# Running sums of eight batches in strips of 32 rows instead of diagonal products

### Which function is being tuned?

```python
x = L0_attn_a_x                                   # (8, 2048, 1024) f32
# first layer, on layernorm(x) over the last axis
Q = x @ Wq; K = x @ Wk; V = x @ Wv                # Wq, Wk, Wv: (1024, 1024)
m = jnp.einsum('btd,bt->td', K, V.sum(axis=-1))   # sum over all 8 batches
s[t] = 0.96875 * s[t-1] + m[t]                    # scan over t from m[1:]
out = S[None] * Q                                 # S: the states, reshaped and transposed
x = x + out
# then: token-routed FFN, a second attention layer with its MLP, the same FFN again
```

### What was edited?

Each tile of 128 rows now holds 32 tokens of four batches, four strips of 32 rows; the host arranges x_all so. A group still has four tiles: in the first group of a step each tile j has the core's own batch in strip j, the second group holds the other four batches. Instead of a diagonal matrix, a tile's weight is a 128x32 matrix (four stacked 32x32 identities scaled by the coefficients), so that one product sums four batches; its 32 output rows go to strip j of the PSUM tile. All 8 tiles go through PE, z is gone, and the mean term is made by the same weights on the column of means. There is one PSUM tile of sums instead of two. ACT takes the statistics of 7 tiles, DVE of 1; normalising the own tile moves from ACT to POOL, in four pieces of 32 rows. The row sums of Wv are made from a transposed Wv: DVE adds pairs of blocks, ACT takes their means, PE sums over the rows by products with ones, whose load has a semaphore of its own; the loads of x no longer wait for Wv. DVE's order of coefficients, copies and dots is new too. The diff leaves out most of the removed lines, which stand in the kernel above.

```diff
         qps = es_ps.enter_context(nc.psum_tensor('qps', [P, D], F32))
...
+        def tile_of(gi, j):
+            return 4 * gi + j
+
+        def wsum_of(gi, j):
+            return wsum[:, (gi % 2 * 4 + j) * QT:(gi % 2 * 4 + j + 1) * QT]
+
+        def bn_tiles(gi):
+            if gi % 2 == 0:
+                return ()
+            return (0,)
...
+            def load_unit(u):
+                k = u % NSLOT
+                s.dma_start(out=ring[:, 2 * k * D:2 * (k + 1) * D].rearrange('p (q d) -> p q d', q=2),
+                            in_=x_all[2 * u:2 * u + 2, :, :].rearrange('q p d -> p q d')).then_inc(sem(f'a_ld{k}'), 16)
+
             for h in range(4):
                 s.dma_start(out=wv32[:, 2 * h * D:2 * (h + 1) * D].rearrange('p (k n) -> p k n', k=2),
                             in_=wD['aWv'].rearrange('(k p) n -> p k n', p=P)[:, 2 * h:2 * h + 2, :]).then_inc(sem(f'a_wv{h}'), 16)
-            s.wait_ge(sem('a_wv1'), at('a_wv1', 16))
             for u in range(NUNIT):
                 if u >= NSLOT:
                     old = u - NSLOT
...
+                    tt, g = old // 4, old % 4 // 2
+                    s.wait_ge(sem('a_ymm'), at('a_ymm', 2 * tt + g + 1))
+                    if g == 0:
+                        s.wait_ge(sem('a_ownln'), at('a_ownln', 2 * tt + old % 2 + 1))
+                load_unit(u)
...
             g.reg_mov(bc_reg, T // 2 - 1)
             g.reg_mov(bc2_reg, T - 1)
             g.reg_mov(bcz_reg, T // 2)
+            g.dma_start(out=cS['ones32'][:, :], in_=cD['ones32']).then_inc(sem('ld_ones'), 16)
             for nm in consts:
-                g.dma_start(out=cS[nm][:, :], in_=cD[nm]).then_inc(sem('ld_c'), 16)
+                if nm != 'ones32':
+                    g.dma_start(out=cS[nm][:, :], in_=cD[nm]).then_inc(sem('ld_c'), 16)
             g.wait_ge(sem('a_wvmm'), at('a_wvmm', 1))
             g.dma_start(out=wq16[:, :].rearrange('p (k n) -> p k n', k=ND),
                         in_=wD['aWq'].rearrange('(k p) n -> p k n', p=P)).then_inc(sem('a_wq'), 16)
+            g.memset(half4[:, :], 0.5)
+            g.drain()
             for gi in range(NGRP):
+                tt = gi // 2
                 g.wait_ge(sem('a_coef'), at('a_coef', gi + 1))
...
+                if gi >= 2:
+                    g.wait_ge(sem('a_ymm'), at('a_ymm', gi - 1))
+                w0 = gi % 2 * 4 * QT
+                g.tensor_tensor(out=wsum[:, w0:w0 + 4 * QT].rearrange('p (j t) -> p j t', j=4),
+                                in0=cS['sum32'][:, :].unsqueeze(1).to_broadcast([P, 4, QT]),
+                                in1=coef[:, 4 * gi:4 * gi + 4].unsqueeze(2).to_broadcast([P, 4, QT]), op=ALU.mult).then_inc(sem('a_diag'), 1)
+                if gi % 2 == 0:
+                    g.tensor_tensor(out=orst[:, QB * tt:QB * (tt + 1)], in0=inv8[:, 4 * gi:4 * gi + 4], in1=half4[:, :], op=ALU.pow)
+                    g.drain()
+                    if tt >= 1:
+                        g.wait_ge(sem('a_owntr'), at('a_owntr', tt))
+                    for j in range(QB):
+                        lanes, n = slice(QT * j, QT * (j + 1)), tile_of(gi, j)
+                        ii = g.tensor_scalar(out=ownln[lanes, :], in0=x_tile(n)[lanes, :], scalar1=mv[lanes, 2 * n:2 * n + 1],
+                                             scalar2=orst[lanes, QB * tt + j:QB * tt + j + 1], op0=ALU.add, op1=ALU.mult)
+                        if j % 2 == 1:
+                            ii.then_inc(sem('a_ownln'), 1)
+                        g.drain()
                 if gi == NGRP - 2:
-                    g.wait_ge(sem('a_ymm'), at('a_ymm', ymm_no(4 * (NT - 2) + 3)))
-                    g.wait_ge(sem('a_z'), at('a_z', NT - 1))
+                    g.wait_ge(sem('a_ymm'), at('a_ymm', 2 * (NT - 2) + 2))
                     g.dma_start(out=wk16[:, :].rearrange('p (k n) -> p k n', k=ND),
                                 in_=wD['aWk'].rearrange('(k p) n -> p k n', p=P)).then_inc(sem('a_wk'), 16)
...
         @blk.scalar
         def attn_a_scalar(s):
 
-            def stats(gi):
-                js = [j for j in range(4) if 4 * (gi % 2) + j not in DVE_STATS]
+            def stats(gi, between=None):
+                js = [j for j in range(4) if j not in bn_tiles(gi)]
                 s.drain()
                 for q, j in enumerate(js):
-                    n = 4 * gi + j
+                    n = tile_of(gi, j)
                     u = unit_of(n)
                     s.wait_ge(sem(f'a_ld{u % NSLOT}'), at(f'a_ld{u % NSLOT}', 16 * (u // NSLOT + 1)))
-                    s.activation(out=scr_s[:, q * D:(q + 1) * D], in_=x_tile(n), func=AF.Identity, scale=1.0 / (32.0 * D),
+                    s.activation(out=scr_s[:, q * D:(q + 1) * D], in_=x_tile(n), func=AF.Identity, scale=-1.0 / D,
                                  accum_out=mv[:, 2 * n:2 * n + 1])
+                if between is not None:
+                    q_evict(between)
                 s.drain()
                 for q, j in enumerate(js):
-                    n = 4 * gi + j
-                    ii = s.activation(out=scr_s[:, q * D:(q + 1) * D], in_=x_tile(n), func=AF.Square, scale=-1.0 / 32.0,
+                    n = tile_of(gi, j)
+                    ii = s.activation(out=scr_s[:, q * D:(q + 1) * D], in_=x_tile(n), func=AF.Square,
                                       bias=mv[:, 2 * n:2 * n + 1], accum_out=mv[:, 2 * n + 1:2 * n + 2])
                 ii.then_inc(sem('a_stat'), 1)
 
...
             def q_evict(tt):
                 s.wait_ge(sem('a_qmm'), at('a_qmm', tt + 1))
...
+                s.activation(out=x_tok[:, tt * D:(tt + 1) * D], in_=qps[:, :], func=AF.Identity, scale=32.0).then_inc(sem('a_qev'), 1)
+
+            for h in range(4):
+                s.wait_ge(sem('a_wvadd'), at('a_wvadd', h + 1))
+                s.activation(out=scr_s[:, h * D:(h + 1) * D], in_=wv32[:, 2 * h * D:(2 * h + 1) * D], func=AF.Identity, scale=-1.0 / D,
+                             accum_out=wvs_col[:, h:h + 1]).then_inc(sem('a_wvrow'), 1)
             for tt in range(NT):
...
+                stats(2 * tt, tt - 2 if tt >= 2 else None)
                 stats(2 * tt + 1)
...
 
         @blk.tensor
         def attn_a_tensor(t):
+            t.wait_ge(sem('ld_ones'), at('ld_ones', 16))
+            for k in range(4):
+                t.wait_ge(sem('a_wvadd'), at('a_wvadd', k + 1))
+                for h in range(2):
+                    t.matmul(qps[:, h * 512:(h + 1) * 512], lhsT=cS['ones32'][:, :],
+                             rhs=wv32[:, 2 * k * D + h * 512:2 * k * D + (h + 1) * 512], start=(k == 0), stop=(k == 3))
+            for k in range(4):
+                t.wait_ge(sem('a_wvrow'), at('a_wvrow', k + 1))
+                ii = t.matmul(mps_sum[:, 0:1], lhsT=cS['ones32'][:, :], rhs=wvs_col[:, k:k + 1], start=(k == 0), stop=(k == 3))
+            ii.then_inc(sem('a_wvmm'), 1)
             t.wait_ge(sem('ld_c'), at('ld_c', total('ld_c')))
...
 
             def y_rows(gi):
...
+                tt, g = gi // 2, gi % 2
+                if g == 0 and tt >= 1:
+                    t.wait_ge(sem('a_ysum'), at('a_ysum', tt))
+                t.wait_ge(sem('a_diag'), at('a_diag', gi + 1))
+                for h in range(2):
+                    for j in range(4):
+                        t.matmul(yps[QT * j:QT * (j + 1), h * 512:(h + 1) * 512], lhsT=wsum_of(gi, j),
+                                 rhs=x_tile(tile_of(gi, j))[:, h * 512:(h + 1) * 512], start=(g == 0), stop=(g == 1))
                 for j in range(4):
...
+                    n = tile_of(gi, j)
+                    ii = t.matmul(mps_sum[QT * j:QT * (j + 1), tt % 2:tt % 2 + 1], lhsT=wsum_of(gi, j),
+                                  rhs=mv[:, 2 * n:2 * n + 1], start=(g == 0), stop=(g == 1))
+                ii.then_inc(sem('a_ymm'), 1)
 
             def own_transpose(tt):
-                t.wait_ge(sem('a_ownln'), at('a_ownln', tt + 1))
...
                 own_transpose(tt - 1)
+                y_transpose(tt - 1)
                 y_rows(2 * tt)
...
 
         @blk.vector
         def attn_a_vector(v):
...
+            for h in range(4):
+                v.wait_ge(sem(f'a_wv{h}'), at(f'a_wv{h}', 16))
+                v.tensor_tensor(out=wv32[:, 2 * h * D:(2 * h + 1) * D], in0=wv32[:, 2 * h * D:(2 * h + 1) * D],
+                                in1=wv32[:, (2 * h + 1) * D:(2 * h + 2) * D], op=ALU.add).then_inc(sem('a_wvadd'), 1)
+
+            def dots(gi, js):
+                for j in js:
+                    n = tile_of(gi, j)
                     u = unit_of(n)
                     v.wait_ge(sem(f'a_ld{u % NSLOT}'), at(f'a_ld{u % NSLOT}', 16 * (u // NSLOT + 1)))
                     v.scalar_tensor_tensor(out=scr_v[:, j % 2 * D:(j % 2 + 1) * D], in0=x_tile(n), scalar=1.0, in1=wvs_bc[:, :],
                                            op0=ALU.mult, op1=ALU.mult, accum_out=dotw[:, n:n + 1])
...
+                    if j in bn_tiles(gi):
```

(117 more changed lines are left out.)

94 lines of the change are left out of this document (13 added, 81 removed).

### What did one profiled run look like?

How to read it: one execution, slowest core, us unless ns; L and a number is a source line. 1 busy time by engine, 2 the same in 40 slices (tenths; PEclk the granted TensorE clock), 3 DMA queues, 4 the chain that set the end, 5 groups by cost and what they waited for, 6 DMA issues and landing times.

```text
span 1770.6 us, 24238 instructions; the slowest of 8 cores (1765.5 to 1770.6 us)
## 1 busy us (share of the span) xinstructions
PE 1611.2 (91%) x8328; PEld 781.4 (44%) x8328; DVE 898.3 (51%) x1749; ACT 739.2 (42%) x1132; POOL 228.5 (13%) x260
## 2 busy tenths in 40 slices
PE   1899999973899998999999999999999999699997
PEld 1344444432544444445554544444444444544443
DVE  4799999698122216746442623742223666421122
ACT  4799999369322124443323312521111224614220
POOL 2222222370210014000000000000010000200002
PEclk9999999995899999999999999999999999699999
DMA  9987876585577958940100011483376000596356
GB/s 270 259 247 228 248 228 214 101 137 147 101 106 104 144 115 172 251 59 1 49 1 24 25 48 48 67 136 48 58 117 111 26 25 38 136 224 94 58 86 95
DMA packets 71654, 205.74 MB, mean 116 GB/s; under 512 B 4288, under 2 KB 6400, under 8 KB 71536
## 3 DMA queue, kind: packets, MB, share of 16 engines
q0 software_dynamic: 40432, 93.83, 33.6%
q1 hardware_dynamic: 31104, 110.38, 20.0%
HBM read 229.09 MB, written 33.82 MB: 148 GB/s over the span
## 4 chain that ended last, share of the span: by engine, by line
PE 68%; ACT 11%; DMA 7%; DVE 3%; issue 3%; ACTq 3%; POOL 2%; DVEq 1%; SPq 1%; POOLq 0%
PE v_h1ps L1279 13%; PE v_h2ps L1296 10%; PE mlp_a L2129 5%; PE mlp_a L2146 5%; ACT scr_s L501 4%; ACT scr_s L496 3%; PE mlp_a L2161 3%; PE ab_bank L1829 3%; PE ab_bank L1822 3%; PE ab_bank L1776 3%; PE ab_bank L1765 3%; PE mlp_r L2161 3%; PE ab_bank L1899 2%; PE ab_bank L1877 2%; DMA ring<-x_all 2%
## 5 line engine op out<-in xcount | busy, mean ns | idle before, releaser
L1279 PE MATMUL v_h1ps<-m_sel_fm,m_w 128*128 128x512 bf16 (+1 forms) x1152 | 228.2, 360 | 4.3 <-DMA m_w<-fW 2.4
L585 PE MATMUL yps<-ring,diag 128*128 128x512 f32 x448 | 202.9, 606 | 28.0 <-POOL diag L447 28.0
L1296 PE MATMUL v_h2ps<-m_w,m_h1q 128*128 128x512 bf16 x1024 | 222.8, 379 | 0.0
L1194 ACT ACTIVATE m_h1q<-v_h1ps,fb_s 128x512 bf16<-128x512 f32 (+1 forms) x144 | 92.0, 640 | 297.5 <-PE v_h1ps L1279 297.4
L1151 DVE SCALAR_TENSOR_TENSOR m_acc<-v_h2ps,w_sel,m_acc 128x512 f32<-128x512 f32 x96 | 71.9, 750 | 247.3 <-PE v_h2ps L1296 218.6
L1279 PEld LDWEIGHTS v_h1ps<-m_sel_fm,m_w 128*128 128x128 bf16 x1152 | 113.4, 99 | 114.6 <-issue 5.2
L671 DVE SCALAR_TENSOR_TENSOR scr_v<-ring,wvs_bc 128x1024 bf16<-128x1024 f32 x128 | 153.2, 1216 | 2.0 <-DMA ring<-x_all 1.7
L1296 PEld LDWEIGHTS v_h2ps<-m_w,m_h1q 128*128 128x128 bf16 x1024 | 99.9, 98 | 120.6
L2097 ACT ACTIVATE gate_prod<-mlp_a 128x512 bf16<-128x512 f32 x64 | 38.2, 597 | 257.0 <-PE mlp_a L2129 256.9
L585 PEld LDWEIGHTS yps<-ring,diag 128*128 128x128 f32 x448 | 84.1, 193 | 124.8 <-issue 124.8
L2146 PE MATMUL mlp_a<-xln_fm,wu_buf 128*128 128x512 bf16 x512 | 112.1, 379 | 1.9 <-DVE gate_prod L2056 1.9
(11 more groups left out here) (337 smaller groups left out, 2269.7 us busy)
## 6 DMA issues: line engine op xcount, KB each, us to landing
ring<-x_all SPq DMA_DIRECT2D x64, 1024.0 KB, 7.9
m_w<-fW POOLq DMA_DIRECT2D x15, 2048.0 KB, 17.5
sel_dram<-m_xn SPq DMA_DIRECT2D x32, 264.0 KB, 2.2
y_dram<-x_tok SPq DMA_DIRECT2D x4, 2048.0 KB, 22.3
x_tok<-y_dram SPq DMA_DIRECT2D x16, 512.0 KB, 4.4
x_tok<-y_dram POOLq DMA_DIRECT2D x16, 512.0 KB, 5.6
out<-x_tok SPq DMA_DIRECT2D x4, 2048.0 KB, 32.5
x_tok<-x_all POOLq DMA_DIRECT2D x14, 512.0 KB, 5.6
```

Source lines behind the costliest of these rows:

```text
L585: ii = t.matmul(yps[tt % 2][:, h * 512:(h + 1) * 512], lhsT=diag_of(n), rhs=x_tile(n)[:, h * 512:(h + 1) * 512], start=(n % B == 0), stop= ...
L1194: s.activation(out=h1q[:, ft * D + r0:ft * D + r0 + w], in_=h1ps[n % 4][:, 0:w], func=AF.Gelu_apprx_tanh, bias=fb1_s[:, q * 8 + ft:q * 8 + ...
L1279: ii = t.matmul(h1ps[n % 4][:, 0:w], lhsT=w1[:, dt * D + ft * P:dt * D + (ft + 1) * P], rhs=sel_fm[:, dt * D + r0:dt * D + r0 + w], start= ...
L1296: ii = t.matmul(h2ps[m % 4][:, :], lhsT=h1q[:, ff * D + rt * P:ff * D + (rt + 1) * P], rhs=w2[:, ff * D + h * 512:ff * D + (h + 1) * 512], ...
```

### What were the times without the change?

| | |
|---|---|
| Time, median of 3 runs | 1771.76 us (1771.55 to 1773.07) |
| Profiled execution | 1772.27 us; span of its slowest core 1770.6 us |
| Cores of that execution | 1765.5 to 1770.6 us, granted clock 0.965 to 0.971 |
| Busy over the span | PE 1611.2, PEld 781.4, DVE 898.3, ACT 739.2, POOL 228.5 us |
| Diagonal products (L585) | 202.9 us busy in 448 instructions |
| DMA | 205.74 MB moved by the queues, mean 116 GB/s |

### What happened to the run time?

New time over old: 1.0279, so slower.

The changed kernel takes 1821.28 us (median of 4 runs, 1820.53 to 1821.92) against 1771.65 us for the kernel before beside it: a ratio of 1.0279, 95% interval 1.0261 to 1.0296, or 49.6 us slower. The profiled execution took 1821.9 us, its cores 1813.0 to 1820.2 us at a granted clock of 0.913 to 0.919 (0.965 to 0.971 before).

What follows compares the result with a forecast made beforehand. ACT was to bound the first stage at 17.2 us a step; gains of 7 (steps), 2 (start) and 3 us (tail), less 0 to 3 us for the clock, made 11 us: 1760 us, range 1747 to 1773.

Steps and rivals of the forecast that it cites:

- Products of different strips overlap and PE falls to about 9 us a step: First stage, PE: the sums' 32 instructions take near a quarter of 14.2 us, PE falling from about 17.2 us a step.
- ScalarE's 17.2 us of work sets the pace: First stage, steady state: ACT bounds the step at 17.2 instead of 17.7 us, giving about 7 us over 14 or 15 steps.
- GpSimd's work comes to at most 13 us a step and fits: First stage, POOL: four pieces of at most 2.6 us each, the 1 us power and the weights fit in the step.
- the bound of 2.6 us: First stage, POOL: each of the four normalisation pieces of a step was to take at most 2.6 us.
- An emptier PE costs up to 3 us of clock, once: Start of the Wk products: emptier PE may get a lower granted clock, costing up to 3 us back.
- An earlier row sum of Wv gives up to 2 us: Start, up to about 62 us: the stage waits for the ring's loads, so this gives at most 2 us.
- The tail gives 3 us: End of the first stage: last group's products take 2 instead of 5.4 us and z is gone, giving 3 us.
- The single PSUM tile costs little: First stage: one PSUM tile of sums costs little while PE has slack; no size was given.
- The way to a slower kernel that was named: First stage: strips do not overlap, PE sets 19.1 us a step, about 1790 us; chance of any slower result 0.14.

### Why was the prediction wrong?

The forecast was 1760 us, in 1747 to 1773 us, and faster; the kernel took 1821.28 us, 49.6 us slower. The main cause is a ring of waits through GpSimd that the sum did not hold: the weights of a step's second group stand behind four pieces of normalisation in GpSimd's order, the copy of the sums waits for the products with these weights, and the next step's coefficients stand behind that copy in VectorE's order. The step takes 19.70 us instead of 17.72 us, 25.8 us over 13 steps. Moving only those weights ahead of the fourth piece brought the step to 18.25 us. Another 16.2 us were lost at the start and 5.2 us in the tail. Taking the copy out from ahead of the coefficients, which would open the ring too, was not run.

- *Products of different strips overlap and PE falls to about 9 us a step:* the overlap was right, the 9 us hold only at the full clock. 16 strip products take 1.92 us where 16 diagonal ones took 7.10 us, 3.7 times as long. But PE was busy 11.4 us a step (103.8 of 180 us), at a mean granted clock of 0.74. The Trainium skill, "TensorE: Matmul & The Clock Gate", "Why this matters for your kernels", gives a gain of 2.38 times for three strips of 32; this trace shows the same kind of overlap, with four strips, and has no case of three.
- *ScalarE's 17.2 us of work sets the pace:* this step failed, though the work was nearly rightly sized. With pieces of 256 of the 1024 columns, those weights ahead of the fourth piece, semaphores for the drains and an early Wk load, ScalarE was busy 97.5% of the time, 16.55 us a step, and the step was 16.97 us, the time 1761.34 us. With the whole pieces no kernel reached that limit: in the changed kernel ScalarE was busy 152.4 of 180 us.
- *GpSimd's work comes to at most 13 us a step and fits:* this is the step on which the forecast failed, and ScalarE's pace with it. The size was right (109.7 us in 180 us, 12.0 us a step), the conclusion was not. Busy time was compared with the step, and what waits behind the last piece was not asked. A piece ran 1.19 to 3.12 us, 2.24 us on average; the bound of 2.6 us, taken from another GpSimd instruction, held for the mean and not for each. In the step shown the pieces keep GpSimd from 214.03 to 224.13 us, and at the 1.19 us of the shortest, with the same gaps, they would take about half of that (an estimate), so the lengthening beside VectorE's work is a large part of the ring.
- *An emptier PE costs up to 3 us of clock, once:* mis-sized. The granted clock was 0.74 from 120 to 300 us (1.00 before), and in each step the second group's products took 3.64 us instead of 1.92 us, on the ring: some 1.7 us a step. With 24 useless products a step behind the projection the clock was 0.96, the step 18.01 us and the kernel 22 us better. VectorE was busy 93% there, as with the weights ahead of the fourth piece, so the two gains are not likely to add; no run has both.
- *An earlier row sum of Wv gives up to 2 us:* wrong; the third step's weights came 16.2 us late. The dots did begin at 28.86 us instead of 32.96 us, but a drain of GpSimd behind the issue of the Wq load lasted until the load had landed, and the first weights came at 60.14 us instead of 40.13 us. With semaphores in place of the drains the first weights came at 39.25 us, the third step's 6.4 us late, and the kernel took 1808.23 us, 39.0 us over before. In that kernel VectorE waits 10.0 us for loads of x between 30 and 95 us (1.7 us before the change) and makes its coefficients in a new order; how the 6.4 us divide was not isolated.
- *The tail gives 3 us:* wrong. The Wk load was issued at 358.70 us, behind the last pieces, 8.6 us after the step's first weights (2.3 us before), and PE waited 8.33 us for it; the tail grew by 5.2 us. With semaphores for drains, moving the issue up ahead of the last pieces shortened the tail from 26.3 to 19.6 us, 2.5 us less than before (22.1 us): the forecast 3 us are there when the load does not wait.
- *The single PSUM tile costs little:* nothing speaks against it. In the steps shown PE's first products wait for weights, not for the copy of the sums.
- The way to a slower kernel that was named (strips that do not overlap, 19.1 us a step, which its terms make 19.0, and 1790 us) was not the one that came.

With semaphores for the drains, the second group's weights ahead of the fourth piece and the Wk load issued behind the last step's first weights, the kernel took 1778.58 us against 1769.26 us before, and its step 18.24 us. What is left in the step is in the main VectorE and GpSimd lengthening each other: beside a piece a 128x4 instruction of VectorE takes 0.86 or 1.03 us instead of 0.17 or 0.16 us and a dot up to 2.0 us instead of 1.2 us; with pieces of 256 columns the two small ones took 0.20 and 0.16 us on average, and VectorE was busy 15.1 us a step instead of 17.0 us. The Trainium skill, "SBUF — State Buffer", "SBUF: two separate sides", says that some VectorE instructions, among them those with two SBUF inputs, and GpSimd ones that read SBUF lock a shared port pair in turn, the other blocking; the pieces agree (1.19 us with VectorE idle at the end of the stage, 3.1 us beside two dots, which have two SBUF inputs). How much of the gain of the short pieces is this and how much the shorter work of GpSimd was not taken apart.

### What carries over to other kernels?

When work moves to an engine that has room, follow the order on that engine: the question is what stands behind the new work and who waits for that, not whether the busy times fit. Look for a ring from one step's signal to the next; its length, not the fullest engine, is then the step. Put a drain of GpSimd where none of its loads is under way, and a DMA issue ahead of long work that does not need to come first. Look at what a relieved TensorE's granted clock becomes in what stays on the ring: here it went from 1.00 to 0.74.

### What did the runs show of the hardware?

- In both places where a drain of GpSimd stood behind its own issue of a load, it lasted until the load had landed: Wq (landing 59.3 us, going on at 60.1 us) and Wk (352.45 and 352.67 us). With a semaphore on the last instruction in its place, GpSimd went on at 39.25 us, some 21 us ahead of the landing of Wq.
- Useless products of TensorE made the kernel 22 us faster: the granted clock rose from 0.74 to 0.96, and 16 products that the step waited for took 1.92 us instead of 3.64 us.
- A GpSimd piece of a quarter of the columns took 0.55 us when it began with no dot of VectorE under way, and 2.39 us beside two dots, as long as a whole one on average (2.24 us). Kernel with the short pieces, core 4:

```profile
203.13 0.55 POOL L445 TENSOR_SCALAR ownln<-ring,a_mv,a_orst 32x256 bf16<-32x256 f32 x1 [0.17 <-POOL ownln L445]
203.29 1.46 DVE L663 SCALAR_TENSOR_TENSOR scr_v<-ring,wvs_bc 128x1024 bf16<-128x1024 f32 x1
203.85 2.39 POOL L445 TENSOR_SCALAR ownln<-ring,a_mv,a_orst 32x256 bf16<-32x256 f32 x1 [0.17 <-POOL ownln L445]
204.68 1.22 DVE L663 SCALAR_TENSOR_TENSOR scr_v<-ring,wvs_bc 128x1024 bf16<-128x1024 f32 x1
```
